# Attention with a router and experts: the shift made by ScalarE and GpSimd, the slot fills put between rounds, the router's products in four column groups

## What was changed

The shift of the next round is made by two copies of ScalarE with factor -1 (one rounded into the high part, one kept whole in `negated`) and a subtraction of GpSimd, in place of two instructions of VectorE; TensorE's wait for the maxima's bank goes by ScalarE's second copy. The fills of `slots_x` go two to a round behind the division of GpSimd. The reciprocal stands in step 5 in place of 8. The router's four products of a tile go into four groups of 32 PSUM rows, from weights padded to 32 columns, and a product with `quarters` adds the four and turns them in one. The splits of the last expert weights stand at other places, and the last residual's bias is added before the last division.

```diff
--- before.py
+++ after.py
@@ -90,7 +90,7 @@
         bank = ctx.enter_context(nc.psum_tensor("bank", [P, 8, CH], F32))
 
         v_cur = sb("v_cur", [P, NKT, 2 * DK])
-        wg_sb = sb("wg_sb", [P, KD, E])
+        wg_sb = sb("wg_sb", [P, KD, 32])
         be_sb = sb("be_sb", [P, D])
         ident = sb("ident", [P, P])
         bq_sb = sb("bq_sb", [P, KD])
@@ -129,6 +129,8 @@
         g_pad = sb("g_pad", [P, 2, P])
         g_padT = sb("g_padT", [P, 2, P])
 
+        negated = g_padT[0:REP * TT, 0, :]
+
         def in_turn(*turns):
             made = []
             for turn in turns:
@@ -177,14 +179,16 @@
 
 
         ORDER = [3, 4, 5, 6, 0, 1, 2, 7]
-        EA = 7
+        EA = 6
         (at_hi0, at_lo0, at_hi1, _, xg, xgT, at_lo1), (we_hi, x2T_hi, x2T_lo) = in_turn(
             [("at_hi0", [P, KD, CH], F32R), ("at_lo0", [P, KD, CH], F32R), ("at_hi1", [P, KD, CH], F32R),
              ("we_hi_early", [P, 4, KD, D], F32R),
              ("xg", [P, 2, D], F32), ("xgT", [P, 2, KD, P], F32),
              ("at_lo1", [P, KD, CH], F32R)],
             [("we_hi", [P, E, KD, D], F32R), ("x2T_hi", [P, 2, KD, P], F32R), ("x2T_lo", [P, 2, KD, P], F32R)])
-        lgT = o_acc[0:E, :]
+
+        lgT = o_acc
+        quarters = gates[:, 4:8, :].rearrange("p n e -> p (n e)")
         at_hl = ((at_hi0, at_lo0), (at_hi1, at_lo1))
 
         xn = arena_p[:, 0:2048].rearrange("p (n d) -> p n d", d=D)
@@ -229,6 +233,8 @@
         m_done = sem("m_done")
         maxq_ready = sem("maxq_ready")
         mT_full = sem("mT_full")
+        neg_hi = sem("neg_hi")
+        max_read = sem("max_read")
         neg_ready = sem("neg_ready")
         ones_ready = sem("ones_ready")
         step_m = sem("step_m")
@@ -351,14 +357,9 @@
 
             pool.wait_ge(parts_stored, 16 * len(PROJ))
 
-            pool.wait_ge(consts, 4)
-            for z in range(NS):
-                pool.dma_start(slots_x[z * P:(z + 1) * P, :], be_sb[:, :]).then_inc(zero_dma, 16)
-
-                pool.wait_ge(zero_dma, 16 * (z + 1))
-            pool.dma_start(be_sb[0:E, :], expert_b).then_inc(wc_dma, 16)
             pool.dma_start(bo_sb[:, :], bo.partition_broadcast(P)).then_inc(wc_dma, 16)
-            pool.dma_start(wg_sb[:, :, :], gate_w.rearrange("(k p) n -> p k n", p=P)).then_inc(wc_dma, 16)
+            pool.wait_ge(consts, 6)
+            pool.dma_start(wg_sb[:, :, 0:E], gate_w.rearrange("(k p) n -> p k n", p=P)).then_inc(wc_dma, 16)
             pool.wait_ge(proj_full, len(PROJ))
 
             def load_expert(e):
@@ -396,6 +397,10 @@
                     pool.dma_start(at_parts[:, row:row + DK, qc * CH:(qc + 1) * CH].rearrange("a d q -> d a q"),
                                    o_hl[32 * h:32 * h + DK, :, :].bitcast(F32)).then_inc(o_dma, 16)
 
+            def shift_lo(j):
+                pool.wait_ge(max_read, j)
+                pool.tensor_tensor(shift[:, 1, :], negated, shift[:, 0, :].bitcast(F32), ALU.subtract).then_inc(neg_ready, 1)
+
             def residual(c):
 
                 pool.wait_ge(s_full, UNITS * (N - NC + c + 1))
@@ -407,20 +412,30 @@
                     tile = x2_all[:, c * TT + t, :]
                     pool.tensor_tensor(tile, tile, bo_sb[:, :], ALU.add).then_inc(xb_ready, 1)
 
+            shift_lo(1)
             for i in range(1, N):
                 if i % NC == 0:
                     pool.wait_ge(pv_done, PRING // REP + NKT * i)
                     place_values(i // NC)
                 divide_outputs(i)
+                if i < N - 1:
+                    shift_lo(i + 1)
                 if i % NC == 0:
                     load_expert(i // NC)
+                for z in range(2 * (i - 1), min(2 * i, NS)):
+                    if z > 0:
+                        pool.wait_ge(zero_dma, 16 * z)
+                    pool.dma_start(slots_x[z * P:(z + 1) * P, :], be_sb[:, :]).then_inc(zero_dma, 16)
+                if 2 * (i - 1) < NS <= 2 * i:
+                    pool.wait_ge(zero_dma, 16 * NS)
+                    pool.dma_start(be_sb[0:E, :], expert_b).then_inc(wc_dma, 16)
                 if i >= N - NC + 1:
                     residual(i - (N - NC) - 1)
                     add_bias_o(i - (N - NC) - 1)
             pool.wait_ge(wc_dma, 16 * (3 + E))
             residual(NC - 1)
+            add_bias_o(NC - 1)
             divide_outputs(N)
-            add_bias_o(NC - 1)
 
             pool.wait_ge(slots_ready, 1)
             for n in range(NKT):
@@ -616,16 +631,30 @@
                 act.wait_ge(o_lo, 1 + i)
                 act.activation(o_acc[:, :], bank[:, 6, :], ACT.Copy).then_inc(o_ready, 1)
 
-            with act.Fori(0, N) as i:
+            def negate_maxima(j):
+                maxima = bank[0:REP * TT, B_MAX, 0:P]
+                act.wait_ge(mT_full, j + 1)
+                act.wait_ge(shift_dma, 1 + 64 * j)
+                act.activation(shift[:, 0, :], maxima, ACT.Copy, scale=-1.0).then_inc(neg_hi, 1)
+                act.wait_ge(neg_hi, j)
+                act.activation(negated, maxima, ACT.Copy, scale=-1.0).then_inc(max_read, 1)
+
+            def round_(i, last):
                 for u in range(UNITS):
                     if u == REP * (BEHIND - 1) + 3:
                         copy_outputs(i)
+                    if u == REP * (MAX_T + 1) and not last:
+                        negate_maxima(i + 1)
                     act.wait_ge(s_full, UNITS * i + u + 1)
                     if u % REP == 0:
 
                         act.wait_ge(pv_done, NKT * i + u // REP + 1)
                     act.activation(probs[:, u % PRING, :], bank[:, ring_bank(("score", u)), :],
                                    ACT.Exp, scale=SCALE).then_inc(p_ready, 1)
+
+            with act.Fori(0, N - 1) as i:
+                round_(i, False)
+            round_(N - 1, True)
 
             copy_outputs(N)
 
@@ -643,7 +672,7 @@
             def logits_evac(k):
                 act.wait_ge(lg_full, k + 1)
                 act.wait_ge(o_lo, 2 + N)
-                act.activation(lgT[:, :], bank[0:E, 6, :], ACT.Copy).then_inc(lgT_ready, 1)
+                act.activation(lgT[:, :], bank[:, 6, :], ACT.Copy).then_inc(lgT_ready, 1)
 
             def deviation2(n):
                 act.wait_ge(var_ready, n + 1)
@@ -660,13 +689,9 @@
                     expert_hi(ORDER[n // 3])
                 if n >= 8 and n % TT == 0:
                     logits_evac(n // TT - 2)
-                if n == 13:
+                if n in (13, 14):
                     act.wait_ge(wo_full, TT * (NC - 1))
-                    expert_hi(ORDER[4])
-                    expert_hi(ORDER[5])
-                if n == 17:
-                    act.wait_ge(wo_full, NKT)
-                    expert_hi(ORDER[6])
+                    expert_hi(ORDER[n - 9])
             logits_evac(NC - 1)
             act.wait_ge(gl_full, 1)
             def transposed_hi(q, b):
@@ -680,6 +705,7 @@
 
             act.wait_ge(gd_ready, 1)
             act.activation(g_exp[:, 1, :, :], g_exp[:, 0, :, :], ACT.Exp).then_inc(ge_ready, 1)
+            act.wait_ge(wo_full, NKT)
             for e in ORDER[EA:]:
                 expert_hi(e)
             with act.Fori(0, NKT // 2) as m:
@@ -702,7 +728,7 @@
         @block.tensor
         def _(pe):
             pe.wait_ge(ident_ready, 1)
-            pe.wait_ge(consts, 4)
+            pe.wait_ge(consts, 7)
 
             def transpose_chunk(c):
                 for t in range(TT):
@@ -770,7 +796,7 @@
                 elif kind == "score":
                     pe.wait_ge(p_ready, len(SBANKS) + UNITS * i + u + 1)
                 else:
-                    pe.wait_ge(neg_ready, min(i, N - 2) + 3)
+                    pe.wait_ge(max_read, min(i, N - 2) + 1)
 
             def score_unit(i, u):
                 kt, h = u // REP, u % REP
@@ -889,8 +915,8 @@
                     pe.wait_ge(lgT_ready, k)
                 pe.wait_ge(gt_evac, 2 + g + 1)
                 for d in range(KD):
-                    mm = pe.matmul(bank[0:E, 6, t * P:(t + 1) * P], wg_sb[:, d, :], xgT[:, g % 2, d, :],
-                                   start=(d == 0), stop=(d == KD - 1))
+                    mm = pe.matmul(bank[32 * d:32 * d + 32, 6, t * P:(t + 1) * P], wg_sb[:, d, :], xgT[:, g % 2, d, :],
+                                   start=True, stop=True)
                 if t == TT - 1:
                     mm.then_inc(lg_full, 1)
 
@@ -899,7 +925,8 @@
                 pe.wait_ge(lgT_ready, k + 1)
                 for t in range(TT):
                     n = k * TT + t
-                    mm = pe.transpose(bank[:, 7, n * E:(n + 1) * E], lgT[:, t * P:(t + 1) * P], ident[0:E, 0:E])
+                    mm = pe.matmul(bank[:, 7, n * E:(n + 1) * E], lgT[:, t * P:(t + 1) * P], quarters[:, 0:E],
+                                   start=True, stop=True)
                 return mm
 
             def attention_tile(n):
@@ -988,10 +1015,12 @@
             dve.memset(v_cur[:, :, DK:2 * DK], 1.0).then_inc(consts, 1)
```

(19 more changed lines are left out.)

## What the kernel has to compute

```python
Q = (x @ Wq + bq).reshape(b, s, 32, 16).transpose(0, 2, 1, 3)   # x is layer-normed
K, V = ...                                                      # 8 heads, each repeated 4 times
attn = softmax(einsum('bhqd,bhkd->bhqk', Q, K) / sqrt(16))
x = x + einsum('bhqk,bhkd->bhqd', attn, V) @ Wo + bo
...
xf = layernorm(x)
gate_logits = xf @ gate_w.T                                     # 8 experts
top_vals, top_idx = top_k(gate_logits, 2)
w = softmax(top_vals)
y_all = einsum('td,eod->teo', xf, expert_w) + expert_b
x = x + sum(take(y_all, top_idx) * w)
```

## Where the time went without the edit

| | |
|---|---|
| time, median of 3 runs | 1886.57 us (1881.07 to 1893.58) |
| profiled execution, its own time | 1873.43 us |
| its span | 1871.7 us |
| TensorE busy | 1672.0 us, 89% |
| TensorE weight loads busy | 803.3 us, 43% |
| VectorE busy | 1428.8 us, 76% |
| ScalarE busy | 1245.8 us, 67% |
| GpSimd busy | 469.3 us, 25% |
| chain that ended last | TensorE 82%, DMA 7%, issue 4%, VectorE 2% |
| of it, by line | L789 30%, L750 22%, L779 14%, L870 8%, DMA slots_x<-be_sb 6% |
| fills of slots_x, L356 | 39 issues of 256 KB, median 2.3 us to landing; GpSimd idle before them 101.7 us |

### Profiler output for the unedited kernel

One profiled execution on the slowest core, in us unless ns is written; L12 is line 12 of the kernel. 1 busy time (PEld: TensorE's weight loads), 2 busy tenths in 40 slices (PEclk: granted clock), 3 DMA queues, 4 the chain that ended last, 5 costly groups with the idle time before them and its releaser, 6 DMA issues.

```text
span 1871.7 us, 38031 instructions
## 1 busy us (share of the span) xinstructions
PE 1672.0 (89%) x13750; PEld 803.3 (43%) x13751; DVE 1428.8 (76%) x1461; ACT 1245.8 (67%) x2287; POOL 469.3 (25%) x699
## 2 busy tenths in 40 slices
PE   5899908999999999999999999999999998559970
PEld 3533303444444444444444444444444456317860
DVE  3297807999999999999999999999999526542214
ACT  2324706888888888888888888888888873303320
POOL 3111122232222223222222322222232351060016
PEclk9996958999999999999999999999999999669995
DMA  6337322122223112212311122221112232054547
GB/s 195 84 107 158 109 101 56 28 47 56 35 37 67 28 28 47 56 36 40 63 28 30 29 55 39 32 50 27 29 30 60 106 90 81 1 193 139 167 136 250
DMA packets 74538, 138.14 MB, mean 74 GB/s; under 512 B 19320, under 2 KB 23432, under 8 KB 73648
## 3 DMA queue, kind: packets, MB, share of 16 engines
q1 hardware_dynamic: 46352, 80.25, 17.9%
q0 software_dynamic: 25616, 54.21, 10.2%
q10 hardware_dynamic: 2448, 1.84, 0.6%
HBM read 82.61 MB, written 52.17 MB: 72 GB/s over the span
## 4 chain that ended last, share of the span: by engine, by line
PE 82%; DMA 7%; issue 4%; DVE 2%; POOL 2%; ACT 1%; ACTq 1%; another core or an unknown queue 0%; SPq 0%; POOLq 0%; DVEq 0%
PE bank L789 30%; PE bank L750 22%; PE bank L779 14%; PE bank L870 8%; DMA slots_x<-be_sb 6%; PE bank L722 3%; PE bank L953 1%; PE bank L931 1%; POOL ys L438 1%; POOL xs L438 1%; PE bank L892 1%; PE bank L737 1%; DVE max_kc L1039 1%; DMA q_st<-q_parts 0%
## 5 line engine op out<-in xcount | busy, mean ns | idle before, releaser
L1039 DVE TENSOR_REDUCE max_kc<-bank 128x1 f32<-128x1024 f32 x1024 | 1240.9, 1222 | 74.3 <-PE bank L750 50.7
L627 ACT ACTIVATE arena_p<-bank 128x512 f32<-128x512 f32 x2048 | 1109.0, 596 | 246.5 <-PE bank L779 217.9
L789 PE MATMUL bank<-arena_p,v_cur 128*32 128x256 f32 x8192 | 661.3, 395 | 5.7 <-issue 5.7
L750 PE MATMUL bank<-k_st,q_st 48*128 48x512 f32 x2048 | 514.9, 501 | 64.2 <-DVE max_kc L1039 58.9
L779 PE MATMUL bank<-q_st,k_st 50*128 50x512 f32 x2048 | 451.1, 411 | 0.3 <-ACT arena_p L627 0.3
L750 PEld LDWEIGHTS bank<-k_st,q_st 48*128 48x128 f32 x2048 | 192.5, 185 | 494.1 <-issue 381.2
L779 PEld LDWEIGHTS bank<-q_st,k_st 50*128 50x128 f32 x2048 | 298.4, 187 | 36.4 <-ACT arena_p L627 22.2
L789 PEld LDWEIGHTS bank<-arena_p,v_cur 128*32 128x32 f32 x8192 | 163.2, 108 | 297.3 <-issue 154.9
L378 POOL DMA_DIRECT2D sums<-o_acc x128 | 63.9, 506 | 265.6 <-ACT o_acc L617 265.4
L381 POOL DMA_DIRECT2D sums_rec<-sums x32 | 18.5, 577 | 427.8 <-DVE sums L1070 427.8
L1160 DVE TENSOR_TENSOR x2T_lo<-bank,x2T_hi 128x512 fp32r<-128x512 f32 x39 | 27.0, 692 | 96.7 <-ACT x2T_hi L633 96.7
(11 more groups left out here) (146 smaller groups left out, 942.4 us busy)
## 6 DMA issues: line engine op xcount, KB each, us to landing
q_st<-q_parts SPq DMA_DIRECT2D x192, 128.0 KB, 4.7
slots_x<-be_sb POOLq DMA_DIRECT2D x39, 256.0 KB, 2.3
xs<-slots_x SPq DMA_DIRECT2D x39, 256.0 KB, 2.7
slots_y<-ys SPq DMA_DIRECT2D x39, 256.0 KB, 2.0
q_parts<-parts SPq DMA_DIRECT2D x16, 512.0 KB, 3.0
we_raw<-in_L_ffn_expert_w POOLq DMA_DIRECT2D x8, 1024.0 KB, 5.9
at_parts<-o_hl POOLq DMA_DIRECT2D x128, 64.0 KB, 2.3
k_st<-k_parts SPq DMA_DIRECT2D x48, 128.0 KB, 4.8
```

The costliest lines, as they stand in the source:

```text
L627: act.activation(probs[:, u % PRING, :], bank[:, ring_bank(("score", u)), :], ACT.Exp, scale=SCALE).then_inc(p_ready, 1)
L750: return pe.matmul(bank[:, 2 + 2 * (m % 2) + q, :], q_st[r:r + CROW, j % SLOTS, h, qt * P:(qt + 1) * P], k_st[r:r + CROW, j // NC % KSLOTS ...
L789: mm = pe.matmul(bank[32 * h:32 * h + 32, 6, half], v_cur[:, kt, :], probs[:, (REP * kt + h) % PRING, half], start=(kt == 0 and part == 0) ...
L1039: dve.reduce_max(max_kc[:, m:m + 1], bank[:, 2 + 2 * (m % 2):4 + 2 * (m % 2), :].rearrange("p a s -> p (a s)"), AX.X).then_inc(m_done, 1)
```

## On the chip

The kernel now needs 4.5% less time.

| | before | after |
|---|---|---|
| time, median of 4 runs | 1883.82 us (1875.10 to 1893.58) | 1800.45 us (1789.48 to 1808.37) |
| ratio after to before | | 0.9552, 95% interval 0.9478 to 0.9626 |
| span of the profiled execution | 1871.7 us | 1806.6 us |
| TensorE, VectorE, ScalarE, GpSimd busy | 89, 76, 67, 25% | 92, 78, 70, 27% |

In a second comparison, on another chip, the same changed kernel took 1799.55 us against 1876.37, ratio 0.9591 (0.9559 to 0.9623). The changed kernel is 4 to 4.5% faster.

What follows compares the result with a forecast made beforehand. It took an early halt behind GpSimd's fills as the main loss and TensorE as nearly gapless in steady rounds: 1886.6 - 59 - 2 - 0 - 13 = 1812 us, about 4 less for the median: 1808 us, 1788 to 1828 in 8 of 10 cases.

Steps and rivals of the forecast that it cites:

- The halt: Early attention rounds: GpSimd's fills, each waited for, hold VectorE's reciprocal; moving them takes off 59 us.
- 2 us for the clock: Early attention rounds: 2 us taken off for the lower clock after the halt.
- The shift: Steady round: VectorE loses two shift instructions, TensorE is busy almost without a gap; counted 0, 9 us to either side.
- the way to slower: Reciprocal moved from step 8 to 5 meets its sums late, 78 us over 31 rounds, about 1903 us; chance of slower 0.02.
- 7.7 us a round: Steady round: ScalarE's exponentials wait 246.5 us for TensorE over 32 rounds, hiding most of its two added copies.
- The router part: Router: products in four column groups, some 9 us, and weight splits, 4 us; together 13 us off.
- what the row promised: Router products: 0.97 us a tile at full clock, 1.87 in slow last tiles, overlapping to about a third in four groups.
- the 9 us that were predicted: Router: four products per tile in four column groups overlap to about a third, some 9 us on the path.
- the splits of the expert weights: Router: weight splits spread out; 4 us off the 3.61 us ahead of a late tile and their VectorE parts.
- the 4 us that the prediction took off: Whole kernel: about 4 us less, since the profiled execution was quicker than the median.

## Afterwards

### Why the prediction was right, and which term of it was mis-sized

The prediction was 1808 us, 1788 to 1828, with 0.95 for faster by over 1%; the kernel took 1800.45 us against 1883.82.

**The main cause.** GpSimd's 39 fills of `slots_x`, each waited for, stood ahead of its first softmax sums. VectorE, in order, stopped at its reciprocal for 59.14 us, and TensorE and ScalarE stopped with it. With the fills moved between the rounds and nothing else changed, the kernel before went from 1873.69 to 1799.08 us, ratio 0.961, where the whole change gave 0.9552 and 0.9591 in its two comparisons. Of these 74.6 us the halt and the restart behind it explain 60. With the fills alone put back into the changed kernel it took 1888.05 us, more than before. So the fills' place is both enough and needed.

**The halt, predicted at 59 us and 2 us for the clock.** Right: the wait of 59.14 us went, and the restart behind it, where 2 us were counted, cost 1.1 us. It was read as the difference of VectorE's wait at the reciprocal over the whole run, 85.0 us, and in the later stretch, 25.9 us.

**The shift, predicted as worth nothing.** Right, within what was measured. With the shift alone back on VectorE the kernel took 1799.26 us, and TensorE's steps after the transpose of the maxima kept their distances within 0.01 us. VectorE was busy for 386.5 of 400 us with the shift and 383.7 without; the rest became waiting for TensorE. A steady round takes 40.88 us with the shift on VectorE and 40.84 without, some 1.2 us in 30 rounds; in the kernel before it takes 40.84 as well. ScalarE's two copies (0.25 and 0.27 us) fit into time in which it would have waited. The prediction put that time at 7.7 us a round, but its 246.5 us hold the halt too; away from the halt ScalarE waited 122.2 us in 22.9 rounds, 5.3 us a round, which was still enough.

**The reciprocal in step 5, the way to slower.** It did not happen: it finds its sums there in the steady rounds.

**The router part, predicted at 13 us, was the mis-sized term.** Its products gave what the row promised, 1.04 us a tile down to 0.42, and the tiles as a whole, between the first normalised tile and the last tile's products, went from 79.1 to 64.6 us. But the stage, from the last value product to the first scatter, gained only 107.2 to 102.3, 4.9 us. The prediction looked at the tiles and left out, as if it cost nothing, what the change does ahead of them. The last residual's bias, which waits for its load to land, now stands before GpSimd's last division, and VectorE waits for that division's sums before it can normalise the router's first tiles:

```profile
1475.37 0.25 DVE L1098 RECIPROCAL sums<-sums 128x16 f32<-128x16 f32 x1 [10.41 <-DMA sums<-o_acc]
```

That start of the stage grew from 11.4 to 20.9 us. With the division alone put first again, the wait was gone, but the kernel took 1802.32 us beside 1799.55: GpSimd's additions then fell among VectorE's normalisations and held them up, as in the kernel before:

```profile
1547.90 5.47 DVE L1134 TENSOR_SCALAR xg<-x_all,mv,rstd 128x512 f32<-128x512 f32 x1 [0.26 <-DVE rstd L1129]
```

```profile
1548.12 4.95 POOL L408 TENSOR_TENSOR x_all<-x_all,bo_sb 128x512 f32<-128x512 f32 x4
```

The 14.5 us that the tiles gained are made up as follows. Some 4.8 are this hold-up: with the fills moved alone, where it happened not to fall so, the tiles took 74.3 us, so it is not the products' or the splits' work. The change ends it by the bias's new place, the same that costs the wait. With the router's products put back into one group the tiles took 69.4 us, 4.9 less again, but 3.9 of these lie in the last three steps from tile to tile, which ran at a granted clock of 1.00 there and 0.50 with the fills alone (6.9 us against 10.8). With the clock alike, the products in four groups are worth 8.5 us, 5.3 in the first twelve steps and 3.2 in the last three, close to the 9 us that were predicted. That leaves about 1 us for the splits of the expert weights, where 4 were predicted; they were not changed alone, so this last share is argued. So in the stage 4.8, 8.5 and about 1 us were won, and 9.5 lost at its start.

In total the router part came to nothing that the times can show. On one chip the fills alone gave 1799.08 us, and the whole change but for the shift, with its router part, 1799.26; on the other chip the whole change gave 1799.55.

**Why the sum still came out.** In part by luck. Measured in the two first traces, the terms are 59.1, 1.1, 0 and 4.9 us, 65 in all, where 74 were predicted, and the two profiled executions do differ by 65 us. But the medians of that comparison differ by 83.4. The 18.3 us between come from which executions were profiled: that of the kernel before lay 10.4 us under its median, that of the changed kernel 7.9 above. So the 9 us too much, 8 at the router and 1 at the clock, were made up by something that the change did not do; the 4 us that the prediction took off for such a difference had the sign right, and no working behind them. The kernel before itself varied: its median was 1883.82 us in this comparison, and 1873.69 and 1876.37 in two later ones. And one stretch ahead of the second round ran at half the granted clock in some executions of one and the same kernel, for 51.9 us in place of 44.1. The two first traces both had it, and differ by 65 us; the trace of the changed kernel without it differs by 73.7 us, of which 62.7 lie in the rounds, 7.7 in that stretch and 4.9 in the router's stage, with 1.6 lost elsewhere. Whether the kernel before meets the slow stretch more often than the changed one stays open; the traces are too few.

### What to carry to other kernels

An engine's queue of transfers, each waited for, blocks everything behind it, so look at what a lightly loaded engine does just before its first job for the others: GpSimd was 25% busy, and its block of fills cost 59 us. A busy share of 97% on a second engine is no promise: where TensorE sets the pace, work taken from VectorE turns into waiting. When products in a stage get faster, look at what the same change puts ahead of the stage.

### What the runs showed of the hardware

A `tensor_scalar` of VectorE from SBUF to SBUF, 0.55 us alone, took 5.46 and 5.47 us in two kernels while GpSimd did four additions of 4.95 us in all. In the run with the fills moved alone the orders fell otherwise: there the normalisation beside the additions took 0.79 us and the four additions 6.48 us, in place of 5.0. The Trainium skill, in "SBUF — State Buffer", section "Who interferes with whom", says that VectorE in its two-port modes, which `tensor_scalar` can enter, and GpSimd take a shared pair of ports for a whole instruction, and that the order of issue decides who is blocked. The two outcomes here agree that either engine can hold up the other. They do not show that the pair goes to the first and for one instruction only: the held normalisation's record begins 0.22 us ahead of the first addition in the kernel before (1547.90 and 1548.12 us), 0.21 us with the last division first, and it was held through all four additions.

Four router products in four column groups took 0.42 us where four accumulated in one group took 1.04 us, with the single matmuls as long (285 and 273 ns on average): they overlap. The Trainium skill, in "TensorE: Matmul & The Clock Gate", section "Part 3: Packing small matmuls — row/col tiling", gives 2.38 times for three column tiles of 512 columns; this case's 2.5 times for four of 128 columns is in that direction.

The granted clock differed between executions of the same kernel in the same stretch (0.50 and 1.00 from 170 to 180 us) with TensorE shown busy for all 10 us in both. In the last router tiles TensorE ran at a granted clock of 1.00 in one trace, with the products in one group, and at 0.50 in the trace of the kernel before, which has the same longer products, as well as in those of the changed kernel with the shorter ones. So the length of the products alone did not decide it; what did was not settled.
